# A one-core transformer layer: first and last chunk in halves of 256 tokens, VectorE's jobs in parts

### Which function is being tuned?

```python
def attn(x, w_qkv, w_out):                       # x is layernorm(x), 2048 x 128
    q, k, v = heads(split(x @ w_qkv, 3))         # 16 heads of 8
    q, k = rope(q), rope(k)
    s = where(causal, einsum('bhqd,bhkd->bhqk', q, k) * 8 ** -0.5, min)
    return merge(softmax(s) @ v) @ w_out

def ffn(x):                                      # x is layernorm(x)
    gate = softmax(x @ router_W.T + router_b)
    w = gate * one_hot_of_top_2(gate); w = w / (w.sum() + 1e-6)
    routed = sum_e(w[e] * (x @ routed_A[e].T) @ routed_B[e].T)
    return x @ base_W.T + base_b + (x @ shared_A.T) @ shared_B.T + routed

x = x + attn(layernorm(x)); out = x + ffn(layernorm(x))
```

### What does the change do?

The first and the last chunk's queries are worked in two pieces of 256 tokens (`PIECES`), the first chunk's projections too (`PREPS`), and the last chunk's finish (`FINISHES`). A piece of 256 tokens has "wide" units (one key tile, two pairs of heads of 256 queries) and, per group, one "half" unit of 128 x 512; a block of values then takes up to two key tiles. In the first half ScalarE copies the transposed input and the values out of PSUM, makes four of the six bfloat16 casts and starts three of the stacking DMAs; VectorE's part is written out, and TensorE transposes row tiles as they are ready. Queries go before keys in projection, split and stacking, and TensorE waits for the new keys only at the first diagonal unit. The jobs L, KP, QP, M and W are taken in two or three parts each, at places of their own; finishing jobs have their own buffers `feat` and `ln`; groups are normalised together once per finish, except in the last. The ring has eight buffers. VectorE's inverse root takes two steps, the second of higher order, for three; GpSimd normalises the second chunk's rows. The fills for the third chunk go to ScalarE's stream (keys before the first unit, queries after the first piece), those for the last chunk to VectorE.

```diff
+FIRST_BY_SP = (("K", 0), ("K", 1), ("K", 2), ("Q", 0), ("K", 3), ("K", 4), ("Q", 5))
+FIRST_BY_ACT = (("Q", 1), ("Q", 3), ("Q", 4))
+FIRST_BY_POOL = (("Q", 2), ("K", 5))
-NPB = 7
+NPB = 8
+PREPS = ((0, 2), (2, 2), (4, 4), (8, 4), (12, 4))
+PIECES = ((0, 2), (2, 2), (4, 4), (8, 4), (12, 2), (14, 2))
+FINISHES = ((0, 4), (4, 4), (8, 4), (12, 2), (14, 2))
...
+def group_work(t0, tiles):
+    if tiles == 4:
+        return ([[("full", kt, (0,)), ("full", kt, (1,))] for kt in range(t0 + 1)]
+                + [[("ends", t0 + 1, (0,)), ("ends", t0 + 1, (1,))], [("mid", t0 + 2, (0, 1))]])
+    wide = [("wide", kt, (0, 1)) for kt in range(t0 + 1)] + [("half", t0 + 1, (0, 1))]
+    return [wide[n:n + 2] for n in range(0, len(wide), 2)]
...
-            "mid": [(0, 2 * P, 2 * P, 0)]}[unit_kind]
+            "mid": [(0, 2 * P, 2 * P, 0)],
+            "wide": [(0, 0, 2 * P, 0)],
+            "half": [(0, P, P, 0)]}[unit_kind]
...
-FIRST_PROJECT = ("L", "T", "K", "KS", "KP", "Q", "QS", "QP", "B", "V")
-PROJECT = ("L", "T", "K", "KS", "KP", "Q", "QS", "V", "QP", "B")
-FINISH = ("A", "O", "M", "X", "R", "W", "U", "F")
-WARM = {"O": 8, "X": 22, "R": 3, "U": 19, "F": 3}
+FIRST_KEPT = ("Q1", "Q2", "BD", "B", "K1", "K2")
+SECOND = ("T", "Q", "QS", "K", "KS", "Q1", "Q2", "BD", "B", "K1", "K2", "V")
+LATER = ("L1", "L2", "L3", "T", "Q", "K", "Q1", "Q2", "BD", "B", "K1", "K2", "V")
+FINISH = ("A", "O", "M1", "M2", "M3", "X", "R", "W1", "W2", "U", "F")
+WARM = {"O": 8, "X": 16, "R": 3, "U": 16, "F": 3}
+ORDER = (
+    [(name, 1) for name in FIRST_KEPT],
+    [(name, 2) for name in SECOND],
+    [(name, 3) for name in LATER] + [(name, 0) for name in FINISH],
+    [(name, 4) for name in LATER] + [(name, 1) for name in FINISH],
+    [(name, 2) for name in FINISH],
+    [(name, 3) for name in FINISH],
+)
 PLACES = (
-    (0, 4, 5, 6, 7, 8, 9, 9, 9, 15),
-    (7, 7, 8, 12, 13, 18, 19, 25, 28, 30, 30, 37, 39, 46, 46, 48),
-    (4, 10, 11, 12, 16, 20, 20, 26, 30, 34, 34, 42, 47, 53, 58, 66),
-    (5, 9, 9, 22, 38, 40, 55, 70),
+    (1, 1, 2, 5, 5, 6),
+    (0, 1, 3, 5, 5, 7, 8, 9, 13, 14, 14, 14),
+    (6, 8, 9, 11, 12, 18, 18, 18, 20, 27, 28, 29, 30, 33, 33, 33, 34, 36, 40, 44, 50, 50, 50, 51),
+    (3, 3, 6, 8, 10, 16, 16, 17, 18, 26, 28, 30, 31, 33, 36, 36, 37, 39, 44, 49, 54, 55, 60, 68),
+    (6, 7, 7, 10, 13, 15, 19, 24, 25, 31, 37),
+    (5, 8, 8, 8, 8, 13, 22, 23, 24, 31, 39),
 )
...
+        # scalar engine, before its first unit
+            fill_keys(0)
+            fill_queries(0)
+            fill_keys(1)
+            turn(0)
+            turn(1)
+            fill_queries(1)
+            act.wait_ge(roped, 1)
+            nc.scalar.copy(parts[:, 0, 0, local(0)], rot[:, 0, local(0)]).then_inc(key_parts, 1)
+            take_v(0)
...
+            first_stack(act, nc.scalar.dma_start, FIRST_BY_ACT, None, queries_by_act)
+            take_v(1)
+            fill_keys(2)
...
+                width = 2 * P if unit["kind"] == "half" else CH
+                probs = pbuf[:, u % NPB, :].rearrange("p (b q) -> p b q", b=2)
+                nc.scalar.activation(probs[:, :, 0:width], ps[:, u % NS, :, 0:width],
                                      ACT.Exp, scale=SCALE).then_inc(exp_ready, 1)
+                if u + 1 == FIRST_UNIT[1]:
+                    fill_queries(2)
...
+        # vector engine, before the loop over the units
+            spread(TC, 1, TC, moments_ready)
+            dve.wait_ge(first_full, 2)
+            rope(0, 0, first_bank(0, "K"), first_bank(0, "KS"))
+            add_up(0, 0).then_inc(roped, 1)
...
+            bound(0).then_inc(bound_ready, 1)
+            rope_second("Q")
+            dve.wait_ge(bound_full, 1)
+            set_flag(0, pm[:, :])
+            rope_second("K")
...
+                    if NEW_PREP[FIRST_UNIT.index(u)] == 2:
+                        last = slice((NC - 1) * CH, NC * CH)
+                        nc.vector.memset(kst[:, :, last].bitcast(F32), ONE_ONE).then_inc(filled_last, 1)
+                        nc.vector.memset(qst[:, :, last].bitcast(F32), 0.0).then_inc(filled_last, 1)
...
+        # tensor engine, in the loop over the units
-                if u in FIRST_UNIT:
-                    c = FIRST_UNIT.index(u)
-                    row_maxima(c)
-                    pe.wait_ge(filled, 2 * c + 2)
-                    wait_for_keys(pe, c)
-                    wait_for_queries(pe, c)
+                if u in FIRST_UNIT and FIRST_UNIT.index(u) in NEW_PREP:
+                    p = NEW_PREP[FIRST_UNIT.index(u)]
+                    row_maxima(p)
+                    wait_for_fill(pe, p)
+                    wait_for_queries(pe, p)
+                if u in NEW_KEYS_UNIT:
+                    wait_for_keys(pe, NEW_KEYS_UNIT[u])
                 scores(u)
```

More of the change, by code:

```diff
@@ L73, in plan @@
 def plan():
     units, blocks = [], []
-    for c in range(NC):
+    for i, (t0, tiles) in enumerate(PIECES):
         for g in range(NG):
[L79 to L87, removed]
+            work = group_work(t0, tiles)
+            for n, members in enumerate(work):
+                mine = list(range(len(units), len(units) + len(members)))
+                for kind, kt, pairs in members:
+                    units.append(dict(i=i, g=g, kind=kind, kt=kt, pairs=pairs, diagonal=kt >= t0, block=len(blocks)))
+                blocks.append(dict(i=i, g=g, units=mine, first=n == 0, last=n == len(work) - 1,
+                                   diagonal=any(units[u]["diagonal"] for u in mine)))
@@ L92 @@
 MASKS_THROUGH = [sum(u["diagonal"] for u in UNITS[:n + 1]) for n in range(len(UNITS))]
-FIRST_UNIT = [next(n for n, u in enumerate(UNITS) if u["c"] == c) for c in range(NC)]
+FIRST_UNIT = [next(n for n, u in enumerate(UNITS) if u["i"] == i) for i in range(NPIECE)]
+NEW_KEYS_UNIT = {next(n for n, u in enumerate(UNITS) if u["i"] == i and u["diagonal"]): p for i, p in NEW_PREP.items()}
 def blocks_by_unit():
@@ L132, with pair_step, value_terms @@
-PLACES = (
[4 rows of a table removed]
-)
-def projections(c):
-    return [(name, c) for name in (PROJECT if c else FIRST_PROJECT)
-            if c < SWAPPED_PRODUCTS or name not in ("KS", "QS")]
+            "mid": [(0, 2 * P, 2 * P, 0)],
+            "wide": [(0, 0, 2 * P, 0)],
+            "half": [(0, P, P, 0)]}[unit_kind]
+def pair_step(unit_kind):
+    return P if unit_kind == "half" else 2 * P
+def value_terms(block):
+    kind = UNITS[block["units"][0]]["kind"]
+    terms = []
+    for u in block["units"] if kind in ("wide", "half", "mid") else block["units"][:1]:
+        kt, step = UNITS[u]["kt"], pair_step(UNITS[u]["kind"])
+        for dk, q0, n, place in pieces(UNITS[u]["kind"]):
+            if len(UNITS[u]["pairs"]) == 2:
+                sources = [(u, (j % 2) * CH + (j // 2) * step) for j in range(GH)]
+            else:
+                sources = [(block["units"][j // 2], (j % 2) * CH + place) for j in range(GH)]
+            terms.append((kt + dk, q0, n, sources))
+    return terms
@@ L146, in schedule @@
+ORDER = (
[6 more added lines that the diff above has]
+)
+PLACES = (
[6 rows of a table added]
+)
 def schedule():
[L149 to L152, removed]
+    jobs, at = [], {}
+    for i, (mine, places) in enumerate(zip(ORDER, PLACES)):
@@ L153, in schedule @@
         assert len(mine) == len(places)
         for job, place in zip(mine, places):
-            at.setdefault(FIRST_UNIT[c] + place, []).append(len(jobs))
+            at.setdefault(FIRST_UNIT[i] + place, []).append(len(jobs))
             jobs.append(job)
     tail = list(range(len(jobs), len(jobs) + len(FINISH)))
[L158 to L163, removed]
@@ L165 @@
-FEEDS = {max(m for m in range(n) if IS_PRODUCT[m] or JOBS[m][0] in MAKES_INPUT)
-         for n in range(len(JOBS)) if IS_PRODUCT[n]}
+    jobs += [(name, NFINISH - 1) for name in FINISH]
+    return jobs, at, tail
+JOBS, JOBS_AT, TAIL_JOBS = schedule()
+IS_PRODUCT = [name in PRODUCT_JOBS for name, _ in JOBS]
+FEEDS = {max([m for m in range(n) if IS_PRODUCT[m] or JOBS[m][0] in MAKES_INPUT], default=None)
+         for n in range(len(JOBS)) if IS_PRODUCT[n]} - {None}
 PRODUCTS = [sum(IS_PRODUCT[:n + 1]) for n in range(len(JOBS))]
+FED = [len([m for m in FEEDS if m < n]) for n in range(len(JOBS))]
@@ L305, in norm_at @@
[L305 to L314, removed]
+        max_masks = [sem(f"max_masks{p}") for p in range(NPREP)]
+        max_scores = [sem(f"max_scores{p}") for p in range(NPREP)]
@@ new lines, in build, with columns, local @@
+        max_taken = [sem(f"max_taken{p}") for p in range(NPREP)]
+        max_vec = [sem(f"max_vec{p}") for p in range(NPREP)]
+        max_rows = [sem(f"max_rows{p}") for p in range(NPREP)]
+        max_stacked = [sem(f"max_stacked{p}") for p in range(NPREP)]
+        block = ctx.enter_context(nc.Block())
+        def columns(p):
+            return slice(PREPS[p][0] * P, (PREPS[p][0] + PREPS[p][1]) * P)
+        def local(p):
+            at = PREPS[p][0] % TC * P
+            return slice(at, at + PREPS[p][1] * P)
```

(182 more changed lines are left out.)

601 lines of the change are left out of this document (329 added, 272 removed).

### Where does the old version spend its time?

How to read it: one execution, slowest core, us unless ns; L and a number is a source line. 1 busy time by engine, 2 the same in 40 slices (tenths; PEclk the granted TensorE clock), 3 DMA queues, 4 the chain that set the end, 5 groups by cost and what they waited for, 6 DMA issues and landing times.

```text
span 334.9 us, 5858 instructions
## 1 busy us (share of the span) xinstructions
PE 293.7 (88%) x2245; PEld 87.5 (26%) x2247; DVE 141.0 (42%) x406; ACT 269.2 (80%) x285; POOL 57.0 (17%) x134
## 2 busy tenths in 40 slices
PE   6867678798986998799999999999999999999885
PEld 2422212122322422222322312222212221211353
DVE  6863783699455147783450202501400100100463
ACT  9907376897986498689999899999999989999100
POOL 0524352031230110300303002003003003001100
PEclk9997998999998799989999999999999999999999
DMA  6370333023400000330000100000000010000001
GB/s 184 97 183 4 94 97 97 1 63 90 134 0 0 28 9 0 97 94 2 0 2 0 34 0 3 2 0 2 1 2 0 3 31 2 0 2 0 2 0 31
DMA packets 13585, 11.64 MB, mean 35 GB/s; under 512 B 1825, under 2 KB 12306, under 8 KB 13554
## 3 DMA queue, kind: packets, MB, share of 16 engines
q1 hardware_dynamic: 13410, 10.84, 11.8%
q0 software_dynamic: 144, 0.39, 0.4%
HBM read 3.88 MB, written 1.05 MB: 15 GB/s over the span
## 4 chain that ended last, share of the span: by engine, by line
PE 28%; DVE 26%; ACT 25%; issue 18%; DMA 1%; DVEq 0%; POOL 0%; ACTq 0%
ACT pbuf L465 25%; PE po L744 11%; PE ps L718 6%; DVE rest L530 3%; DVE oq L513 2%; DVE xn L505 2%; PE pm L772 2%; PE pm L769 2%; DVE rest L544 2%; DVE rot L536 1%; DVE stats L487 1%; DVE rot L523 1%; PE pm L753 1%; PE ps L843 1%; PE pm L766 1%
## 5 line engine op out<-in xcount | busy, mean ns | idle before, releaser
L465 ACT ACTIVATE pbuf<-ps 128x1024 f32<-128x1024 f32 x272 | 253.0, 1129 | 40.5 <-PE ps L718 40.1
L744 PE MATMUL po<-pbuf,va 128*9 128x512 f32 (+3 forms) x1280 | 145.7, 539 | 2.7 <-DVE oq L513 1.6
L718 PE MATMUL ps<-qst,kst 64*128 64x512 bf16 (+3 forms) x640 | 98.9, 357 | 10.8 <-ACT pbuf L465 3.9
L444 POOL TENSOR_SCALAR_AFFINE_SELECT pbuf<-pbuf 128x256 f32<-128x256 f32 (+1 forms) x112 | 50.1, 462 | 241.3 <-ACT pbuf L465 240.9
L718 PEld LDWEIGHTS ps<-qst,kst 64*128 64x128 bf16 x640 | 25.5, 94 | 136.9 <-ACT pbuf L465 119.0
L513 DVE STREAM_TRANSPOSE oq<-po 128x512 f32<-128x512 f32 x16 | 11.5, 716 | 94.3 <-PE po L744 94.1
L744 PEld LDWEIGHTS po<-pbuf,va 128*9 128x9 f32 x1280 | 21.4, 89 | 49.7 <-issue 40.5
L769 PE MATMUL pm<-xnT,wqkv 128*128 128x512 f32 x16 | 10.0, 707 | 2.9 <-DVEq L635 2.9
L843 PE MATMUL ps<-kst 128*128 128x512 bf16 x53 | 12.3, 379 | 0.2 <-issue 0.2
L472 ACT ACTIVATE gate<-lg 128x24 f32<-128x24 f32 x1 | 0.2, 223 | 13.8 <-DVE lg L620 13.8
L530 DVE TENSOR_TENSOR rest<-pm,sinT 32x512 f32<-32x512 f32 x16 | 11.0, 687 | 0.3
(11 more groups left out here) (87 smaller groups left out, 173.4 us busy)
## 6 DMA issues: line engine op xcount, KB each, us to landing
kst<-parts SPq DMA_DIRECT2D x23, 128.0 KB, 2.5
qst<-parts SPq DMA_DIRECT2D x22, 128.0 KB, 2.4
xs<-x_dram SPq DMA_DIRECT2D x4, 256.0 KB, 3.0
cosT<-rope_c_dram SPq DMA_DIRECT2D x4, 256.0 KB, 4.3
sinT<-rope_s_dram SPq DMA_DIRECT2D x4, 256.0 KB, 4.9
out_dram<-xs SPq DMA_DIRECT2D x4, 256.0 KB, 2.3
wqkv<-w_qkv_dram SPq DMA_DIRECT2D x1, 320.0 KB, 5.3
qst<-parts POOLq DMA_DIRECT2D x2, 128.0 KB, 2.9
```

Of the source, the lines that this page charges most:

```text
L444: ins = nc.gpsimd.affine_select(out=edge, in_=edge, compare_op=ALU.is_ge, fill=0.0, base=0, pattern=[[0, edge.shape[1]], [1, P]], channel_ ...
L465: nc.scalar.activation(pbuf[:, u % NPB, :], ps[:, u % NS, :, :].rearrange("p b q -> p (b q)"), ACT.Exp, scale=SCALE).then_inc(exp_ready, 1)
L718: ins = nc.tensor.matmul(ps[:, u % NS, e, at * 2 * P + place:at * 2 * P + place + n], side(kst, e)[:, g * 2 + pair, key:key + P], side(qst ...
L744: ins = nc.tensor.matmul(po[32 * j:32 * j + DH + 1, q0:q0 + n], va[:, blk["kt"] + dk, head, :], pbuf[:, buf % NPB, at:at + n], start=blk[" ...
```

### How fast was the old version?

| | before |
|---|---|
| time, median of 3 | 336.75 us |
| profiled execution: time, span | 336.67 us, 334.9 us |
| PE busy | 293.7 us (88%), 2245 instructions |
| ACT busy | 269.2 us (80%), 285 instructions |
| DVE busy | 141.0 us (42%), 406 instructions |
| POOL busy | 57.0 us (17%), 134 instructions |
| ACT's waits for the scores of a unit | 40.1 us in 27 waits, longest 7.9 us |

### What was predicted before the run?

The prediction took a stream of 272 ScalarE instructions, 24.49 to 310.1 us, with the start before and a serial end behind, as the path. Sum: 336.75 - 7 (start) - 14 (stalls) - 8 (end) + 3 (added work) = 311 us, range 302 to 323.

### Faster or slower?

Run time went down by 4.9%.

The changed kernel takes 319.78 us (median of 4 runs, 319.61 to 320.22), the kernel before 337.03 us beside it: a ratio of 0.9505, interval 0.9457 to 0.9553. It is 17 us faster. The profiled execution has a span of 318.1 us, 16.8 less. Ratios are of runs in the chip's faster state, so they need not be the quotients of the medians, which take in every run.

The account below looks back on a forecast made before the run.

Parts of the forecast that it names:

- start: Before the first exponential at 24.49 us: 256 columns and ScalarE's help bring it to 17.5 us, minus 7.
- stalls: Waits in ScalarE's stream, about 38 us lost: small job parts, ring of eight, queries ahead of keys save about 14.
- end: Serial chain from 310.1 to 334.9 us: two tiles for four and a shorter inverse root, 24.8 to about 17, minus 8.
- jobs in small parts: In ScalarE's stream: one of three changes that together should save about 14 of 38 us lost.
- new work: Added to the kernel: eight more exponentials, a fill between them and more group changes, plus 3 us.
- The strongest way to the other side: Last 116 units: TensorE 25% longer on narrow products, adding 20 us, new waits eat stalls' gain: 341 us; slower 0.08.

### Why was the prediction right, and which terms were too large?

The forecast was 311 us within 302 to 323, faster; measured were 319.78 us against 337.03. The direction held, and so did the sum's shape, a start, stalls and an end; 17 us came of the 26 that were forecast, because each of the three gains was put too high. The largest cause of the stalls' gain, the new places of the jobs, is not among the reasons that the prediction gave, so that the stalls' term came within 4.2 us is in part luck.

- **Main cause.** The gain has two large parts. First, TensorE no longer stands in front of products whose inputs VectorE has yet to make. With only the second chunk's row of job places put back, the changed kernel took 328.6 us, 8.8 more. Its second chunk needed 61.7 us from its fourth unit to the third chunk's first, against 51.8 in the changed kernel and 59.1 before; TensorE's waits for VectorE's signals there were 8.1 us, against 2.8. The kernel before with later places in that row took 333.1 us, 3.95 less, with 53.6 us for the stretch. Second, the serial end holds two token tiles and not four: with the last chunk whole the kernel took 324.9 us, 5.1 more, with 23.6 us behind the last exponential for 18.1.
- **The cut jobs earn their part, and not as I first thought.** The prediction named "jobs in small parts" within its 14 us of stalls, without a reason. VectorE has few things to take between two parts, so I then expected nothing of it. With the parts taken together the kernel took 325.2 us (at the place of the last part) and 325.8 us (at that of the first): 5.4 and 6.0 more. A long job in front of a PSUM evacuation holds up TensorE's value products; behind it, it holds up the next projection; cut at the evacuation it does neither. The loss lies before the second chunk's fourth unit and at the beginning of the third chunk; the stretch between, where the places count, took 51.9 and 51.6 us. Each size was measured with the other edits in place, so they are not to be added.
- **The stalls were the term that was furthest off.** The prediction set minus 14 for stalls and plus 3 for new work, so the stream of exponentials should have shrunk by 11 us; it went from 286.5 to 279.5, by 7.0. ScalarE's waits for scores behind its first exponential went from 32.2 to 22.4 us, by 9.8 and not 14; new work took 2.8 of that back, where 3 was forecast. I had counted the constant fill on ScalarE but not the two on VectorE for the last chunk, 1.76 us each, ahead of an evacuation of PSUM. TensorE waited 5.42 us for that evacuation. With the fills moved into a later wait of VectorE the kernel took 316.3 us, 3.45 less, some 2.5 of it from the fills themselves. That is more than half of the 4.2 us by which this term was too large; where the rest went stays open.
- **The start.** Forecast was a first exponential at 17.5 us, measured 20.52. VectorE reaches the second chunk's statistics before the first rotation and waits 1.86 us for that chunk's input, then works 1.2 us on it; the first rotation starts at 10.95 us. TensorE's eight products for keys and queries run from 8.30 to 10.27 us, and the rotation needs the first four, done near 9.3 us by an estimate from these two times. So about 1.7 us of the 3.0 can be put down to the order of VectorE's steps; this is read from the trace and was not tried. Part of the rest is a difference between runs: five other kernels with the same start came to their first exponential at 19.41 to 19.99 us, with 0.97 to 1.36 us of this wait.
- **The end.** Forecast was 17 us behind the last exponential, from 24.8; measured were 18.1, from 23.9, since the 310.1 us from which the prediction counts is the end of the last exponential but one. The halved steps do not take half the time. The evacuation went from 0.73 to about 0.45 us, the added residual from 0.70 to 0.44, and the chain of small steps of the inverse root, 0.17 to 0.18 us each with the issue between them, takes 1.8 us with two tiles and with four.
- **The strongest way to the other side did not come.** It had TensorE 25% slower on narrow products and the last chunk limited by it. TensorE was busy 75.9 of 80 us with them and 75.7 without, and the stream ended at 300.05 us with narrow units and at 299.9 us with wide ones.

Not tried alone: the eighth buffer and queries ahead of keys, the other two reasons that the prediction gave for the stalls, and ScalarE's help at the start. What these gave is not shown.

The first steps in the changed kernel, of TensorE and of VectorE, for the start:

```profile
8.30 1.97 PE L978 MATMUL ps<-xnT,wqkv 128*128 128x256 f32 x8
...
9.74 0.87 DVE L614 BATCH_NORM_STATS2 stats<-xs 128x6 f32<-128x128 f32 x4 [1.86 <-DMA xs<-x_dram]
10.65 0.38 DVE L617 BATCH_NORM_AGGREGATE mv<-stats 128x2 f32<-128x6 f32 x4
10.95 0.39 DVE L659 TENSOR_TENSOR rot<-ps,cosT 128x256 f32<-128x256 f32 x1
```

### What carries over to other kernels?

Where two engines take shared jobs in a fixed order, place each product by the time at which its input is made, and look for its wait in the trace: putting one row of places back cost 8.8 of the 17 us here, with no work removed. Cut a long job where a short, urgent one (a PSUM evacuation) has to pass; and when work is moved to an engine with idle time, look at what stands behind it: 3.5 us of fills held TensorE for 5.4. A serial end is shortened by making its last piece smaller, if the stream before it has the slack for narrower units.

### What did the runs show of the hardware?

A wait of TensorE was followed by a stretch at the lower clock. Busy time and clock by stretch, changed kernel (PE, PEld, DVE, ACT, POOL, then clock and DMA):

```profile
44.00:50.00 6.00, 5.40 (x76) 2.50 (x68) 5.10 (x11) 4.88 (x7) 2.38 (x6) 1.00 0.48 130
50.00:55.00 5.00, 0.00 (x0) 0.00 (x0) 3.83 (x3) 1.55 (x2) 0.00 (x0) 0.76 0.78 201
55.00:57.00 2.00, 1.90 (x18) 0.57 (x20) 0.00 (x0) 0.00 (x0) 0.00 (x0) 0.50 0.40 143
57.00:59.00 2.00, 2.00 (x20) 0.49 (x20) 0.00 (x0) 1.43 (x2) 0.00 (x0) 0.50 0.00 0
```

With the fills that caused the wait moved to a later place, there is no such gap here:

```profile
55.00:57.00 2.00, 1.95 (x18) 0.33 (x14) 1.79 (x13) 2.00 (x4) 0.00 (x0) 1.00 0.12 44
```

The granted clock fell while TensorE stood still for 5.42 us, and for the four microseconds after it the engine ran at 0.50, the lower of its two levels, 1.2 GHz: sixteen value products of 256 columns took 1.89 us there, at 55.10, and 0.84 us at 48.31. The Trainium skill (TensorE: Matmul & The Clock Gate, Part 1) says that the throttled clock is the default and that activity releases it; the trace agrees, with 0.50 after the gap and 1.00 where the gap was taken away. I had put no price on this in the prediction.
